# Layer 0's transposed activations built from a transposed input and fetched rows, in place of four TensorE transposes

**Profile.** How to read it: one execution, slowest core, us unless ns; L and a number is a source line. 1 busy time by engine, 2 the same in 40 slices (tenths; PEclk the granted TensorE clock), 3 DMA queues, 4 the chain that set the end, 5 groups by cost and what they waited for, 6 DMA issues and landing times.

```text
span 1504.4 us, 33837 instructions
## 1 busy us (share of the span) xinstructions
PE 1475.4 (98%) x11188; PEld 1420.0 (94%) x11188; DVE 1225.3 (81%) x4243; ACT 1075.8 (72%) x2697; POOL 798.7 (53%) x1740
## 2 busy tenths in 40 slices
PE   8999999999999999999999999999999999999986
PEld 7899999999999999999999999999999999999976
DVE  5788888888888888888888888888888888888862
ACT  4667777777777777777777777777777777777752
POOL 2555555555555555555555555555555555555441
PEclk9999999999999999999999999999999999999997
DMA  4101101101101111111110110110110110110000
GB/s 176 36 25 50 50 26 50 50 26 50 51 28 48 50 35 42 51 40 36 50 43 33 50 43 33 51 43 33 51 44 33 50 43 33 50 43 23 22 15 15
DMA packets 29807, 64.71 MB, mean 43 GB/s; under 512 B 3393, under 2 KB 11969, under 8 KB 29633
## 3 DMA queue, kind: packets, MB, share of 16 engines
q1 hardware_dynamic: 29632, 62.54, 12.3%
HBM read 45.75 MB, written 16.78 MB: 42 GB/s over the span
## 4 chain that ended last, share of the span: by engine, by line
PE 95%; DVE 2%; issue 1%; ACT 1%; POOL 0%; POOLq 0%; ACTq 0%
PE psum L357 24%; PE psum L359 24%; PE psum L358 24%; PE psum L402 9%; PE psum L485 4%; PE psum L520 4%; PE psum L423 2%; PE psum L544 2%; PE psum L554 1%; PE psum L431 1%; PE psum L456 1%; PE psum L368 1%; ACT normed L736 0%; DVE x L1276 0%; DVE stats L1060 0%
## 5 line engine op out<-in xcount | busy, mean ns | idle before, releaser
L1425 POOL TENSOR_TENSOR var_eps<-moments,eps_ln 128x2 f32<-128x2 f32 x256 | 51.5, 201 | 365.6 <-DVE moments L1068 365.6
L357 PE MATMUL psum<-wk_hi,h0T_hi 128*128 128x256 f32 (+1 forms) x768 | 232.4, 303 | 5.2 <-DVE h0T_lo L970 3.4
L359 PE MATMUL psum<-wk_hi,h0T_lo 128*128 128x256 f32 (+1 forms) x768 | 216.2, 282 | 0.0
L358 PE MATMUL psum<-wk_lo,h0T_hi 128*128 128x256 f32 (+1 forms) x768 | 215.8, 281 | 0.0
L1435 POOL TENSOR_TENSOR rstd<-var_eps,minus_half 128x2 f32<-128x2 f32 x256 | 177.7, 694 | 0.0
L357 PE MATMUL psum<-w_hi,h3T_hi 128*128 128x256 f32 x512 | 151.5, 296 | 6.6 <-DVE zb_lo L973 3.7
L1482 POOL TENSOR_TENSOR trans<-alpha,row_inv 128x256 f32<-128x256 f32 x64 | 39.4, 615 | 216.9 <-DVE row_inv L1165 216.9
L357 PEld LDWEIGHTS psum<-wk_hi,h0T_hi 128*128 128x128 f32 x768 | 145.0, 189 | 9.8 <-DVE h0T_lo L970 3.8
L357 PE MATMUL psum<-w_hi,rT_hi 128*128 128x256 f32 x512 | 153.2, 299 | 0.0
L358 PEld LDWEIGHTS psum<-wk_lo,h0T_hi 128*128 128x128 f32 x768 | 145.6, 190 | 2.7
L358 PE MATMUL psum<-w_lo,h3T_hi 128*128 128x256 f32 x512 | 146.0, 285 | 0.0
(11 more groups left out here) (158 smaller groups left out, 5342.1 us busy)
## 6 DMA issues: line engine op xcount, KB each, us to landing
pair_in<-in_pairs SPq DMA_DIRECT2D x63, 512.0 KB, 3.6
out_x<-x SPq DMA_DIRECT2D x64, 256.0 KB, 2.0
aT_late<-in_pairs SPq DMA_DIRECT2D x64, 128.0 KB, 3.5
x<-in_w SPq DMA_DIRECT2D x2, 512.0 KB, 9.3
pair_in<-in_pairs SPq DMA_DIRECT2D x2, 256.0 KB, 4.2
wk_f<-in_wk SPq DMA_DIRECT2D x1, 512.0 KB, 5.9
w_f<-in_w SPq DMA_DIRECT2D x1, 512.0 KB, 8.2
bk_f<-in_bk SPq DMA_DIRECT2D x1, 384.0 KB, 6.3
```

The source lines that it names most:

```text
L357: pe.matmul(dst, lh, rh, start=first, stop=False)
L358: pe.matmul(dst, lh, rl, start=False, stop=False)
L359: last = pe.matmul(dst, ll, rh, start=False, stop=n == len(terms) - 1)
L1425: pool.tensor_tensor(var_eps[layer][:], moments[layer][:, :, 1], eps_ln[:], ALU.add)\
```

**Starting point.**

- median of 3 runs: 1506.3 us (1502.46 to 1506.34)
- the profiled execution: 1506.23 us, span 1504.4 us
- granted TensorE clock, mean: 0.994 of full speed
- TensorE matmul busy: 1475.4 us (98%)
- VectorE busy: 1225.3 us (81%)
- ScalarE busy: 1075.8 us (72%)
- GpSimd busy: 798.7 us (53%)
- DMA: 64.71 MB, mean 43 GB/s
- the chain that ended last: 95% TensorE

**Task.**

```python
def _layernorm(x, axis=-1, eps=1e-05):
    m = jnp.mean(x, axis=axis, keepdims=True)
    v = jnp.var(x, axis=axis, keepdims=True)
    return (x - m) / jnp.sqrt(v + eps)
...
def _L0_gnn_ref(X, A, Wv, bv, aw, ab, Wk, bk):
    Xw = X @ Wv + bv
    sj = Xw @ aw[:d, 0]
    si = Xw @ aw[d:, 0]
    e = jax.nn.leaky_relu(sj[:, None, :] + si[:, :, None] + ab[0], negative_slope=0.2)
    alpha_matrix = A * jnp.exp(e)
    transition = alpha_matrix / (jnp.sum(alpha_matrix, axis=-1, keepdims=True) + 1e-12)
    Xk = X
    for k in range(Wk.shape[0]):
        H = H + Xk @ Wk[k] + bk[k]
        Xk = jnp.einsum('bij,bjd->bid', transition, Xk)
    return jax.nn.relu(H)
...
h = jnp.maximum(_layernorm(x, axis=-1), 0.0)
x = x + _L0_gnn_ref(h, adj, ...)
h = jnp.maximum(_layernorm(x, axis=-1), 0.0)
x = x + _L1_gnn_ref(h, adj, ...)
...
```

**Change tried.** The host adds a third part to each pair's load: x transposed, with features on partitions. 1/std and shift of each node, which GpSimd makes as a 128x2x2 tile, are stored to DRAM and read back broadcast over all partitions, so that each partition holds them as rows. GpSimd multiplies and adds them to the transposed x; ScalarE applies ReLU while it rounds, VectorE applies max with 0 while it takes the rest. `turn_h0` and `norm0` are gone. The lists of stages are in another order on every engine: the end of the old `step` (zb, y0, turn_h2, output, qkv of the pairs at lags 2, -1, 1) is now the head of the next step.

```diff
-        pair_in = sb("pair_in", [N, SLOTS, G * (D + 2 * N)])
+        pair_in = sb("pair_in", [N, SLOTS, G * (2 * D + 2 * N)])
...
+        xT_in = pair_in[:, :, G * (D + 2 * N):].rearrange("p u (g c n) -> p u g c n", g=G, c=KD)
...
+        norm0_cols = sb("norm0_cols", [N, 2, G])
+        norm0_rows = sb("norm0_rows", [N, N, 2, G])
...
+            def norm0_rows_by_dram(s, k):
+
+                if s.on(k):
+                    sp.wait_ge(shift_done[0], s.n(k))
+                    sp.dma_start(norm0_dram[s.i - k], norm0_cols[:]).then_inc(norm0_written, 16)
+                    sp.wait_ge(norm0_written, 16 * s.n(k))
+                    if s.past(k + 1):
+                        sp.wait_ge(h0T_raw_done, s.n(k + 1))
+                    sp.dma_start(norm0_rows[:], norm0_dram[s.i - k].partition_broadcast(N))\
+                      .then_inc(norm0_rows_loaded, 16)
...
             def step(s):
...
+                norm0_rows_by_dram(s, -3)
+                late_ahead(s, 0)
+                load_ahead(s, 0)
+                store(s, 3)
...
-            def turn_h0(s, k):
-                if s.on(k):
-                    pe.wait_ge(normed_done[0], s.n(k))
-                    blocks(h0T_ps, of_pair(normed[0])).then_inc(h0T_ready, 1)
...
@@ TensorE @@
             def step(s):
+                zb(s, 3, 0)
+                zb(s, 3, 1)
+                y0(s, 0, 0)
+                turn_h2(s, 2)
+                y0(s, 0, 1)
+                output(s, 3, 0)
+                qkv(s, 2, 0)
                 qkv(s, 2, 1)
                 output(s, 3, 1)
-                y2(s, -1, 0)
                 mean_k(s, 2, 0)
                 mean_k(s, 2, 1)
+                y2(s, -1, 0)
                 y2(s, -1, 1)
...
                 conv1(s, 0, 0)
                 propagate2(s, 1, 0)
-                turn_h0(s, -2)
                 propagate2(s, 1, 1)
...
@@ ScalarE @@
-            def norm0(s, k):
-                if s.on(k):
-                    if s.past(k + 1):
-                        act.wait_ge(h0T_ready, s.n(k + 1))
-                    norm(0, x_in[:, s.slot(k, SLOTS)], rstd[0], s.n(k))
...
             def h0T_part(s, k):
                 if s.on(k):
-                    act.wait_ge(h0T_ready, s.n(k))
+                    act.wait_ge(h0T_raw_done, s.n(k))
                     if s.past(k + 1):
                         act.wait_ge(y0_ready, s.n(k + 1))
-                    copy(joined(h0T_hi), h0T_ps).then_inc(h0T_hi_done, 1)
+                    copy(joined(h0T_hi), h0T_raw[:].rearrange("p g c n -> p (g c n)"), ACT.Relu).then_inc(h0T_hi_done, 1)
...
@@ VectorE @@
             def h0T_rest(s, k):
                 if s.on(k):
                     dve.wait_ge(h0T_hi_done, s.n(k))
-                    rest(joined(h0T_lo), h0T_ps, joined(h0T_hi)).then_inc(h0T_done, 1)
+                    dve.scalar_tensor_tensor(out=joined(h0T_lo), in0=h0T_raw[:].rearrange("p g c n -> p (g c n)"),
+                                             scalar=0.0, in1=joined(h0T_hi).bitcast(F32),
+                                             op0=ALU.max, op1=ALU.subtract).then_inc(h0T_done, 1)
...
@@ GpSimd @@
+            def h0T_normed(s, k):
+
+                if s.on(k):
+                    def row(n):
+                        return norm0_rows[:, :, n].rearrange("p n g -> p g n").unsqueeze(2).broadcast_to([N, G, KD, N])
+
+                    pool.wait_ge(norm0_rows_loaded, 16 * s.n(k))
+                    pool.wait_ge(pair_loaded[s.slot(k, SLOTS)], s.loads(k))
+                    pool.tensor_tensor(h0T_pre[:], xT_in[:, s.slot(k, SLOTS)], row(0), ALU.mult)\
+                        .then_inc(h0T_pre_done, 1)
+                    pool.wait_ge(h0T_pre_done, s.n(k))
+                    if s.past(k + 1):
+                        pool.wait_ge(h0T_done, s.n(k + 1))
+                    pool.tensor_tensor(h0T_raw[:], h0T_pre[:], row(1), ALU.add).then_inc(h0T_raw_done, 1)
...
             def step(s):
...
                 inverse_std(s, -3, 0)
                 inverse_std(s, 1, 2)
+                h0T_normed(s, -2)
+                residual1(s, 0)
+                r_mean(s, 0, 0)
                 r_mean(s, 0, 1)
-                residual1(s, 0)
+                inverse_std(s, -1, 1)
+                residual0(s, -2)
+                scaled_incidence(s, -2)
...
+    xt = a["x"].transpose(0, 2, 1).reshape(len(adj) // g, g, -1, n, n).transpose(0, 3, 1, 2, 4)
+    pairs = np.concatenate([per_pair(a["x"]), per_pair(adj), per_pair(adj.transpose(0, 2, 1)),
+                            xt.reshape(len(adj) // g, n, -1)], axis=2)
```

More of the change, by code:

```diff
@@ L34, with build_program @@
 SLOTS = 4
-def build_program(nc, pairs, wk_in, wv0_in, cols_in, w1_in, w2_in, wqkv_in, w3_in, bk_in, b1_in, b2_in, out):
+def build_program(nc, pairs, wk_in, wv0_in, cols_in, w1_in, w2_in, wqkv_in, w3_in, bk_in, b1_in, b2_in, norm0_dram, out):
     G, N, D = 2, 128, 256
@@ L91, in build_program @@
         a_in = pair_in[:, :, G * D:G * (D + N)].rearrange("p u (g n) -> p u g n", g=G)
-        aT_in = pair_in[:, :, G * (D + N):].rearrange("p u (g n) -> p u g n", g=G)
+        aT_in = pair_in[:, :, G * (D + N):G * (D + 2 * N)].rearrange("p u (g n) -> p u g n", g=G)
+        xT_in = pair_in[:, :, G * (D + 2 * N):].rearrange("p u (g c n) -> p u g c n", g=G, c=KD)
         deg_max = sb("deg_max", [N, 2, G, 1])
@@ L112, in build_program @@
         table_junk = sb("table_junk", [N, G])
-        shift = [sb(f"shift{n}", [N, G]) for n in range(4)]
-        rstd = [sb(f"rstd{n}", [N, G]) for n in range(4)]
-        normed = [sb(f"normed{n}", [N, G, D]) for n in range(4)]
+        norm0_cols = sb("norm0_cols", [N, 2, G])
+        norm0_rows = sb("norm0_rows", [N, N, 2, G])
+        shift = [norm0_cols[:, 1]] + [sb(f"shift{n}", [N, G])[:] for n in range(1, 4)]
+        rstd = [norm0_cols[:, 0]] + [sb(f"rstd{n}", [N, G])[:] for n in range(1, 4)]
+        normed = [None] + [sb(f"normed{n}", [N, G, D]) for n in range(1, 4)]
+        h0T_pre = sb("h0T_pre", [N, G, KD, N])
+        h0T_raw = sb("h0T_raw", [N, G, KD, N])
         held = sb("held", [N, 1])
@@ L194, in build_program @@
         ak_ps = psum[:, 2, 0:G * (ATT + 1)].rearrange("p (g a) -> p g a", g=G)
-        h0T_ps = whole(2)
         wrow_ps, r0_ps, rT0_ps, out_ps = halves(3), whole(3), whole(3), wide(3)
@@ L225, in build_program @@
         moments_done, rstd_done, shift_done, normed_done = (
-            [sem(f"{name}_done{n}") for n in range(4)]
+            [None if (name, n) == ("normed", 0) else sem(f"{name}_done{n}") for n in range(4)]
             for name in ("moments", "rstd", "shift", "normed"))
+        norm0_written, norm0_rows_loaded, h0T_pre_done = sem("norm0_written"), sem("norm0_rows_loaded"), sem("h0T_pre_done")
         r_mean_done = [sem(f"r_mean_done{g}") for g in range(G)]
@@ L241, in build_program @@
         tT_ready, tT_hi_done, tT_done = sem("tT_ready"), sem("tT_hi_done"), sem("tT_done")
-        h0T_ready, h0T_hi_done, h0T_done = sem("h0T_ready"), sem("h0T_hi_done"), sem("h0T_done")
+        h0T_raw_done, h0T_hi_done, h0T_done = sem("h0T_raw_done"), sem("h0T_hi_done"), sem("h0T_done")
         y2_ready, y2_hi_done, y2_done = sem("y2_ready"), sem("y2_hi_done"), sem("y2_done")
@@ L313, in load_late @@
             def load_late(slot, pair):
-                sp.dma_start(aT_late[:, slot], pairs[pair][:, G * (D + N):].rearrange("p (g n) -> p g n", g=G))\
+                sp.dma_start(aT_late[:, slot], pairs[pair][:, G * (D + N):G * (D + 2 * N)].rearrange("p (g n) -> p g n", g=G))\
                   .then_inc(late_loaded[slot], 16)
@@ L332, in _, with load_ahead, late_ahead, store @@
             load_pair(3, 3)
-            def step(s):
[L335 to L345, removed]
+            def load_ahead(s, k):
+                if s.on(k - SLOTS) and s.past(k):
+                    sp.wait_ge(x1_done, s.n(k))
+                    load_pair(s.slot(k, SLOTS), s.i - k + SLOTS)
+            def late_ahead(s, k):
+                if s.on(k):
+                    if s.past(k + SLOTS):
+                        sp.wait_ge(ak_ready, s.n(k + SLOTS))
+                        sp.wait_ge(aT_done, s.n(k + SLOTS))
+                    load_late(s.slot(k, SLOTS), s.i - k)
+            def norm0_rows_by_dram(s, k):
[7 more added lines that the diff above has]
+                      .then_inc(norm0_rows_loaded, 16)
+            def store(s, k):
+                if s.on(k):
+                    sp.wait_ge(x4_done, s.n(k))
+                    sp.dma_start(out[s.i - k], x4[:].rearrange("p g d -> p (g d)")).then_inc(stored, 16)
+            def step(s):
+                norm0_rows_by_dram(s, -3)
+                late_ahead(s, 0)
+                load_ahead(s, 0)
+                store(s, 3)
             steps(step, step, step)
@@ L560, in turn_h3 @@
                     pe.wait_ge(normed_done[3], s.n(k))
-                    pe.wait_ge(x2_done, s.n(1))
+                    pe.wait_ge(x2_done, s.n(k - 1))
```

(310 more changed lines are left out.)

**Effect.** Run time went up by 5.6%.

The changed kernel takes 1589.84 us (median of 4 runs, 1585.41 to 1593.24) against 1505.28 us: a ratio of 1.0563, 95% interval 1.0529 to 1.0597. It is 84.6 us slower. The profiled execution has a span of 1590.1 us, granted clock 0.988.

A forecast was written before the change was run, and what follows sets the result against it. The prediction took TensorE's back-to-back stream to bound the middle of the run: -28 us from the transposes and +10 at the start give -18 us, so 1488 us, between 1474 and 1504.

The forecast's parts named there:

- TensorE sets the pace, and the four transposes hold it for 0.44 us a step: Mid-run: TensorE runs matmuls back to back, 22.45 us a step; turn_h0's four transposes hold its stream for 0.44 us.
- What replaces them is off that path: Each step: the row trip through DRAM (2.0 and 3.5 us) and two GpSimd operations fit within most of 22.45 us.
- 28 us come back from the transposes: TensorE's stream: removing four transposes saves 0.44 us over 64 pairs, 28 us, nearly all on the path setting the end.
- GpSimd's operations cost 1.3 us each and don't matter: GpSimd, each step: two added 128x512 operations of 1.3 us each stay off the path, as GpSimd is 53% busy.
- strongest way to the other side: TensorE, each step: new order or GpSimd's additions ahead of r_mean and residual1 leave 0.7 us wait; +27 us, 1533 us.
- The start pays 13 us, of which 3 come back: Start: first layer-0 product 13 us later, rows queuing behind loads; about 3 return through weight preparation and second pair's wait.

**Why the prediction was wrong.**

The prediction was 1488 us, 18 us faster. The kernel became 84.6 us slower.

**The main cause: the pair's load stands behind the fetch of the rows in SyncE's in-order list.** The changed kernel with the pair's load and the small load of the adjacency's transpose put ahead of the store and fetch of the rows takes 1514.3 us in place of 1589.8; no engine waited for the small load in the changed kernel, so the pair's load is what counts. Here is a step of the changed kernel on SyncE (start us, length us):

```profile
829.72 0.33 SPq L355 DMA_DIRECT2D norm_dram<-norm_cols  x1
835.81 0.32 SPq L359 DMA_DIRECT2D norm_rows<-norm_dram  x1
836.23 0.38 SPq L319 DMA_DIRECT2D aT_late<-in_pairs  x1
836.66 0.42 SPq L316 DMA_DIRECT2D pair_in<-in_pairs  x1
```

And VectorE's operation that frees the slot of this load, then what SyncE waited for from 600 to 1048 us (total, times, longest):

```profile
814.52 1.26 DVE L1205 TENSOR_TENSOR x<-x_gain,xb 128x512 f32<-128x512 f32 x1
...
SPq L355 <- POOL norm_cols L1466: 301.0, 19, 18.1
SPq L358 <- POOL h0T_raw L1490: 101.9, 18, 5.9
```

The slot was free when VectorE had written x1, at 815.8 us; the load was issued at 836.66, 21 us later. SyncE had waited for the shift (829.7 us) and then some 6 us more for GpSimd to finish with the only `norm_rows` buffer. The load takes 6 us among its neighbours, and `stats0` (VectorE's statistics of a new pair) needs it within the next step. The chain of waits shows the loop, with the length of each piece:

```profile
813.51 5.52 DMA pair_in<-in_pairs
...
819.40 0.41 DVE stats L1076
...
820.10 0.27 DVE qk_junk L1269 x4
820.41 0.43 PE psum L575 x2
...
827.56 0.88 DVE x L1248 x2
...
829.34 0.74 DVE r_pre L1223
830.09 0.66 DVE stats L1076 x2
...
832.47 1.57 POOL h0T_pre L1485
834.11 1.63 POOL h0T_raw L1490
835.81 0.32 SPq L359
836.23 0.38 SPq L319
836.66 6.21 DMA pair_in<-in_pairs
```

Load, statistics, `weights` (qk_junk), TensorE's transposes of w, layer 1, the statistics of its result, GpSimd's two operations on the transposed x, fetch of the rows, next load: 23.15 us from load to load in this step. The loop, not TensorE's work, sets the step of 23.63 us. What lies on the loop costs its full length: with 256 KB of each later load left out (the transposed x, which then stays stale) the load landed 0.7 us sooner, the step was 0.76 us shorter and the kernel took 1547.0 us, 43 us less. GpSimd's two operations lie on the loop too, with 1.57 and 1.63 us, because SyncE waits for them before it fetches into the one buffer. A second buffer for the rows, or short operations in this order of DMAs, was not tried, so how much of the 75 us either would give back is not shown. The Trainium skill, page "DMA: Bandwidth & Descriptors", section "Anatomy of one DMA — SWDGE (gpsimd) path", says that DMA engines do not wait on semaphores and any such wait happens on the issuing sequencer before dispatch. The trace agrees: SyncE issued nothing between 830.05 and 835.81 us, though the pair load had nothing left to wait for.

Point by point:

- **TensorE sets the pace, and the four transposes hold it for 0.44 us a step.** True of the kernel before. By the start-to-start times of the timeline from 600 to 1060 us (from the start of one group to the start of the next), TensorE's transposes of normalised tiles took 1.23 us a step before and 0.71 after.
- **"What replaces them is off that path" - this is the step that failed.** The prediction compared the latency of the new trip, 2.0 + 3.5 us (measured: 1.4 + 4.2), with a step of 22.45 us, and was right that layer 0's own data had time: in the middle TensorE never waits for h0T. It did not ask what else stands in the list that now waits. The change put the pair load behind two waits of SyncE, and nothing in the sum was for that; it cost 75 us.
- **28 us come back from the transposes.** Even with the pair's load first, a step is 22.33 us, not 22.01 (22.45 less 0.44): of 0.44 us only 0.12 is kept, 7 us in 55 steps. By the same start-to-start times, with the load first against the kernel before, about 0.21 us a step went to `mean_k` (TensorE's products of qk with the adjacency) and the gap before it, 0.08 to the score rows, and 0.09 to the transposes of r. GpSimd's work explains the first: with the load first and its two operations cut to 2 of 128 columns, the gap and `mean_k` are back at their length before the change, and the step is (1389.60 - 168.38) / 55 = 22.20 us. The rest may go with the new order of the lists, which was not tried by itself, so this stays argued.
- **GpSimd's operations cost 1.3 us each and don't matter.** They take 1.56 and 1.63 us, and they delay `r_mean`, and through it ScalarE's copy of qk. The prediction's strongest way to the other side was a wait of 0.7 us a step from these operations or from the new order, 45 us in all; with the load first, cutting the operations down gave back 5.7 us. In the changed kernel itself they also lie on the loop, which the prediction did not see.
- **The start pays 13 us, of which 3 come back.** The first layer-0 product started at 30.21 us in place of 15.70, so 14.5 us later, and the 13 us were about the right size. With the pair's load first, the span is 8.7 us above that of before though the 55 middle steps are 6.6 us shorter, so start and end cost 15 us together and the 3 us did not come back. The second pair's first product still waited 1.51 us for its transposed input, against 1.68 before. One reason may stand in the clock: TensorE waited 9.4 us before the first product, and the granted clock from 30 to 35 us was 0.50, the lower of the two levels (1.2 GHz), where it was 1.00 before the change. With the first rows issued ahead of the weight loads, that product started at 21.55 us at a clock of 1.00, and the kernel took 1506.95 us, 7.3 us less than with the pair's load first alone.

Put together from the runs: +75 us for the late pair load, +15 for the start and end, -7 for what is left of the transposes, +83 of the measured 84.6. The last two terms are what the run with the pair's load first splits into, so of the three only the 75 us are shown by a run of their own.

**What to carry to other kernels.**

A DMA queue issued by one engine is a list like any other engine's: before a DMA that waits for computed data is put into it, look at every DMA behind it, at when its buffer came free and when its data is needed. A transfer off the critical path by its own latency can still hold up a load that feeds the next step, and then closes a loop over the step, in which each microsecond counts. Put loads that wait for little ahead of round trips that wait for much, and read the issue times in the timeline of the DMA queue, not only the times to landing.

**What the runs showed of the hardware.**

Two of VectorE's operations with both inputs and the output in SBUF stood still while GpSimd worked on 128x512 elements. Groups between 600 and 1048 us (count, busy us, mean ns), first of the kernel before, then of the changed one:

```profile
L1187 DVE TENSOR_TENSOR x<-x_gain,xb 128x512 f32<-128x512 f32 x20 | 13.8, 692 | 0.7
...
L970 DVE TENSOR_TENSOR aT_lo<-aT_late,aT_hi 128x256 fp32r<-128x256 f32 x20 | 8.3, 417 | 0.0
```

```profile
L1205 DVE TENSOR_TENSOR x<-x_gain,xb 128x512 f32<-128x512 f32 x19 | 25.5, 1341 | 0.7
...
L986 DVE TENSOR_TENSOR aT_lo<-aT_late,aT_hi 128x256 fp32r<-128x256 f32 x19 | 20.8, 1094 | 0.0
```

The same sizes took 692 and 417 ns before and 1341 and 1094 ns after. In the run with the pair's load first (1514.3 us) two operations stand side by side in the timeline:

```profile
814.64 1.15 DVE L986 TENSOR_TENSOR aT_lo<-aT_late,aT_hi 128x256 fp32r<-128x256 f32 x1
...
813.93 1.57 POOL L1485 TENSOR_TENSOR h0T_pre<-pair_in,norm_rows 128x512 f32<-128x512 f32 x1
```

GpSimd ends at 815.50 us and VectorE 0.29 us later, at 815.79. Operations that read PSUM did not change: x_gain took 680 ns before and 681 after. With the load first and GpSimd's new operations cut to 2 of 128 columns, the 128x512 addition is back at 693 ns, but the other is not:

```profile
L986 DVE TENSOR_TENSOR aT_lo<-aT_late,aT_hi 128x256 fp32r<-128x256 f32 x20 | 23.9, 1196 | 0.0
```

There it runs beside GpSimd's old addition `x1b`, so what counts is which GpSimd operation runs at the same time, and not only the two new ones. The Trainium skill, page "SBUF — State Buffer", section "SBUF: two separate sides", says that a VectorE instruction with two SBUF inputs and a GpSimd instruction that reads SBUF exclude each other for the whole instruction, and the one that comes second waits. The trace agrees: the VectorE operation above started second and ended after GpSimd's. In the changed kernel this adds 1.3 us a step to VectorE, which had room for it once the pair load was early: the run with the load first has no wait of TensorE for VectorE in the middle.
